# One-hot routing lists in 16 bits with the column innermost, built on VectorE, and the gather list ahead of the scatter list

### Which function is being tuned?

```python
def _moe(x, Wg, W1, b1, W2, b2, W3, b3):
    xt = x.reshape(-1, Hm)                      # 4096 tokens
    gout = xt @ Wg.T
    topv, topi = jax.lax.top_k(gout, K)         # K = 2 of E = 8 experts
    w = jax.nn.softmax(topv, axis=-1)
    comb = jnp.einsum('tke,tk->te', jax.nn.one_hot(topi, E, dtype=x.dtype), w)
    g = jnp.einsum('th,efh->etf', xt, W1) + b1[:, None, :]
    v = jnp.einsum('th,efh->etf', xt, W2) + b2[:, None, :]
    h = jax.nn.silu(g) * v
    eo = jnp.einsum('etf,ehf->eth', h, W3) + b3[:, None, :]
    out = jnp.einsum('eth,te->th', eo, comb)
x = _layernorm(x + _moe(...))
```

### Which lines change?

Both comparisons and the high product move to 16-bit operands, with the eight columns of a block innermost; a widened 16-bit index row (`iota_m`) is made once, earlier. The high product moves to VectorE for all eight columns; GpSimd has none, and ScalarE keeps one operation per block. TensorE reads one column with a step of eight elements. Behind the last block the gather list is made first and has its own semaphore; the experts follow; the gates' places and the scatter list come after the first tile's token remainder.

```diff
--- before.py
+++ after.py
@@ -44,7 +44,6 @@
 MOE_TILES = TOK * TOPK // P + NE - 1
 LIST_COLS = MOE_TILES + 2
 HOT = 8
-POOL_HOT = 5
 DUMP = TOK * TOPK
 GT = 2
 GROUPS = ROWTILES // GT
@@ -288,7 +287,7 @@
         top = view(1, ROWTILES, NE)
         topi = view(1, ROWTILES, NE, dt=U32)
         choice = view(1, TOPK, ROWTILES)
-        lane_hot = view(1, 2, HOT, P, dt=BF16)
+        lane_hot = view(1, 2, P, HOT, dt=BF16)
         used[1] -= 2 * HOT * P // 2
         past = xgT_space[:, 0:LIST_COLS * NE].rearrange("p (t e) -> p t e", e=NE)
         onehot = view(1, TOPK, ROWTILES * NE)
@@ -299,8 +298,10 @@
         cum_a, cum_b = view(1, NE), view(1, NE)
         slot = view(1, TOPK, ROWTILES)
         slot_i, tile_i, lane_i = (view(1, TOPK * ROWTILES, dt=I32) for _ in range(3))
-        tile_f, lane_f = view(1, TOPK * ROWTILES), view(1, TOPK * ROWTILES)
-        tile_hot, code_hot = view(1, 2, HOT, LIST_COLS), view(1, 2, HOT, 2 * LIST_COLS, dt=BF16)
+        tile_f, lane_f = view(1, TOPK * ROWTILES, dt=BF16), view(1, TOPK * ROWTILES, dt=BF16)
+        tile_hot = view(1, 2, LIST_COLS, HOT, dt=BF16)
+        code_hot = [view(1, 2, LIST_COLS, HOT, dt=BF16) for _ in range(2)]
+        iota_m, rowtile_b = view(1, P, HOT, dt=BF16), view(1, ROWTILES, dt=BF16)
         hi_s, code, empty = view(1, LIST_COLS), view(1, LIST_COLS), view(1, LIST_COLS)
         expert_f = view(1, LIST_COLS)
         expert = sb("expert", [P, LIST_COLS], I32)
@@ -346,7 +347,9 @@
         g_ca, g_cq, g_res, g_ve, g_rs, g_n, g_res2 = sem("ctx_added"), sem("ctx_rounded"), sem("x_plus_bias"), sem("var_eps"), sem("rstd"), sem("prob_normed"), sem("x1_plus_bias")
         r_d, r_e, r_pre, r_hot, r_list, r_tab = sem("route_dve"), sem("route_exp"), sem("prefix_mm"), sem("hot_ready"), sem("list_mm"), sem("tables_ready")
         r_gap = sem("logit_gap")
+        r_iota = sem("iota_bf16")
         r_lane, r_tile, r_low, r_high = sem("lane_hot"), sem("tile_hot"), sem("code_low"), sem("code_high")
+        r_gat, r_sca = sem("gather_list"), sem("scatter_list")
         s_sum, s_gate = sem("sum_rows_set"), sem("gates_out")
 
         m_in, m_out = [sem(f"tokens_in{h}") for h in range(ROWBUFS)], [sem(f"rows_out{h}") for h in range(2)]
@@ -750,7 +753,7 @@
                 pe.wait_ge(r_low, c + 1)
                 pe.wait_ge(r_high, c + 1)
                 for m in range(HOT):
-                    last = mm(PS[:, 2, 0:2 * LIST_COLS], lane_hot[:, c % 2, m, :], code_hot[:, c % 2, m, :],
+                    last = mm(PS[:, 2, 0:2 * LIST_COLS].rearrange("p (a b) -> p a b", a=2), lane_hot[:, c % 2, :, m], code_hot[c % 2][:, :, :, m],
                               start=c == 0 and m == 0, stop=(c + 1) * HOT + m == ROWTILES * TOPK + HOT - 1)
                 last.then_inc(r_list, 1)
             for e in range(6, NE):
@@ -968,9 +971,7 @@
                 if c >= 2:
                     act.wait_ge(r_list, c - 1)
                 act.wait_ge(r_tile, c + 1)
-                for m in range(POOL_HOT, HOT):
-                    A(code_hot[:, c % 2, m, LIST_COLS:], tile_hot[:, c % 2, m], ACT.Copy, scale=float((c * HOT + m) % ROWTILES))
-                A(code_hot[:, c % 2, :, 0:LIST_COLS], tile_hot[:, c % 2], ACT.Copy, scale=cst[:, low:low + 1]).then_inc(r_low, 1)
+                A(code_hot[c % 2][:, 0], tile_hot[:, c % 2], ACT.Copy, scale=cst[:, low:low + 1]).then_inc(r_low, 1)
 
 
 
@@ -1319,6 +1320,8 @@
                         best_two(k * n, min((k + 1) * n, ROWTILES - TT))
                     if k == TT - 1:
                         out_mean_var(r)
+                        V.tensor_copy(iota_m, cst[:, C_IOTA:C_IOTA + P].unsqueeze(2).to_broadcast([P, P, HOT])).then_inc(r_iota, 1)
+                        V.tensor_copy(rowtile_b, cst[:, C_CODE:C_CODE + ROWTILES]).then_inc(r_iota, 1)
                         x2_rows(r, 0)
                         x2_rows(r, 1)
 
@@ -1380,37 +1383,46 @@
             done(V.tensor_copy(tile_f, tile_i))
             done(V.tensor_copy(lane_f, lane_i))
 
+            ve.wait_ge(r_iota, 2)
             for c in range(ROWTILES * TOPK // HOT):
                 cols = slice(c * HOT, (c + 1) * HOT)
+                first = c * HOT % ROWTILES
                 if c >= 2:
                     ve.wait_ge(r_list, c - 1)
-                V.tensor_tensor(tile_hot[:, c % 2], cst[:, C_IOTA:C_IOTA + LIST_COLS].unsqueeze(1).to_broadcast([P, HOT, LIST_COLS]),
-                                tile_f[:, cols].unsqueeze(2).to_broadcast([P, HOT, LIST_COLS]), ALU.is_equal).then_inc(r_tile, 1)
-                V.tensor_tensor(lane_hot[:, c % 2], cst[:, C_IOTA:C_IOTA + P].unsqueeze(1).to_broadcast([P, HOT, P]),
-                                lane_f[:, cols].unsqueeze(2).to_broadcast([P, HOT, P]), ALU.is_equal).then_inc(r_lane, 1)
+                V.tensor_tensor(tile_hot[:, c % 2], iota_m[:, 0:LIST_COLS], tile_f[:, cols].unsqueeze(1).to_broadcast([P, LIST_COLS, HOT]),
+                                ALU.is_equal).then_inc(r_tile, 1)
+                V.tensor_tensor(lane_hot[:, c % 2], iota_m, lane_f[:, cols].unsqueeze(1).to_broadcast([P, P, HOT]),
+                                ALU.is_equal).then_inc(r_lane, 1)
+                ve.wait_ge(r_tile, c + 1)
+                V.tensor_tensor(code_hot[c % 2][:, 1], tile_hot[:, c % 2],
+                                rowtile_b[:, first:first + HOT].unsqueeze(1).to_broadcast([P, LIST_COLS, HOT]), ALU.mult).then_inc(r_high, 1)
+
+            ve.wait_ge(r_list, ROWTILES * TOPK // HOT)
+            done(V.tensor_copy(hi_s, PS[:, 2, LIST_COLS:2 * LIST_COLS]))
+            done(V.scalar_tensor_tensor(code, hi_s, float(TOPK * P), PS[:, 2, 0:LIST_COLS], ALU.mult, ALU.add))
+            done(V.tensor_scalar(hi_s, code, -1.0, 0.0, ALU.add, ALU.max))
+            done(V.tensor_copy(code_i, hi_s))
+            V.tensor_scalar(gather_l[:, :].bitcast(I32), code_i, 1, None, ALU.logical_shift_right).then_inc(r_gat, 1)
 
             done(V.tensor_tensor(past, cst[:, C_IOTA:C_IOTA + LIST_COLS].unsqueeze(2).to_broadcast([P, LIST_COLS, NE]),
                                  ca.unsqueeze(1).to_broadcast([P, LIST_COLS, NE]), ALU.is_ge))
             done(V.tensor_reduce(expert_f, past, AX_X, ALU.add))
             done(V.tensor_scalar(expert_f, expert_f, float(NE - 1), None, ALU.min))
-            done(V.tensor_copy(expert[:, :], expert_f))
-
-            ve.wait_ge(r_list, ROWTILES * TOPK // HOT)
-            done(V.tensor_copy(hi_s, PS[:, 2, LIST_COLS:2 * LIST_COLS]))
-            done(V.scalar_tensor_tensor(code, hi_s, float(TOPK * P), PS[:, 2, 0:LIST_COLS], ALU.mult, ALU.add))
-            done(V.tensor_scalar(empty, code, 0.0, cst[:, C_LANE + 1:C_LANE + 2], ALU.is_equal, ALU.mult))
-            done(V.tensor_scalar(hi_s, code, -1.0, 0.0, ALU.add, ALU.max))
-            done(V.tensor_tensor(empty, empty, code, ALU.add))
-            done(V.tensor_scalar(empty, empty, -1.0, None, ALU.add))
-            done(V.tensor_copy(entry_i, empty))
-            V.tensor_scalar(scatter_l[:, :].bitcast(I32), entry_i, 1, None, ALU.logical_shift_right)
-            done(V.tensor_copy(code_i, hi_s))
-            V.tensor_scalar(gather_l[:, :].bitcast(I32), code_i, 1, None, ALU.logical_shift_right).then_inc(r_tab, 1)
-            done(V.tensor_scalar(part_i, code_i, 1, None, ALU.bitwise_and))
-            done(V.tensor_copy(choice_hot[:, :, 1], part_i))
-            done(V.tensor_scalar(choice_hot[:, :, 0], choice_hot[:, :, 1], -1.0, 1.0, ALU.mult, ALU.add))
+            V.tensor_copy(expert[:, :], expert_f).then_inc(r_tab, 1)
             for e in range(NE // 2, NE):
                 w1_rest(e)
+
+            def gate_places():
+                done(V.tensor_scalar(part_i, code_i, 1, None, ALU.bitwise_and))
+                done(V.tensor_copy(choice_hot[:, :, 1], part_i))
+                done(V.tensor_scalar(choice_hot[:, :, 0], choice_hot[:, :, 1], -1.0, 1.0, ALU.mult, ALU.add))
+
+            def scatter_places():
+                done(V.tensor_scalar(empty, code, 0.0, cst[:, C_LANE + 1:C_LANE + 2], ALU.is_equal, ALU.mult))
+                done(V.tensor_tensor(empty, empty, code, ALU.add))
+                done(V.tensor_scalar(empty, empty, -1.0, None, ALU.add))
+                done(V.tensor_copy(entry_i, empty))
+                V.tensor_scalar(scatter_l[:, :].bitcast(I32), entry_i, 1, None, ALU.logical_shift_right).then_inc(r_sca, 1)
 
 
             def expert_of(s):
@@ -1446,9 +1458,12 @@
                 V.scalar_tensor_tensor(yo[:, h, :], b3_b[:, ds(e * DIM, DIM)], slot_gate[:, ds(s, 1)], PS[:, 6, 0:DIM], ALU.mult, ALU.add)\
                  .then_inc(m_yo, 1)
 
+            ve.wait_ge(r_tab, 1)
+            tokens_rest(*tile(0, 0))
+            gate_places()
+            pick_gate(*tile(0, 0))
+            scatter_places()
             ve.wait_ge(s_w3, 16 * 2)
-            pick_gate(*tile(0, 0))
-            tokens_rest(*tile(0, 0))
             gate_bias(*tile(0, 0))
             pick_gate(*tile(0, 1))
             tokens_rest(*tile(0, 1))
```

(13 more changed lines are left out.)

### What does the profiler show before the change?

The page is one execution under the profiler, slowest core; times in us unless marked ns, Lnnn a source line. Parts: engine busy times, 40 slices in busy tenths (PEclk is TensorE's granted clock), DMA queues, the critical chain, the costliest instruction groups (busy, mean ns, idle before and its releaser), DMA issues.

```text
span 1442.6 us, 27326 instructions
## 1 busy us (share of the span) xinstructions
PE 1299.1 (90%) x8200; PEld 925.1 (64%) x8200; DVE 994.0 (69%) x3227; ACT 729.1 (51%) x1923; POOL 592.2 (41%) x846
## 2 busy tenths in 40 slices
PE   5798999899899899899999989986799999999990
PEld 4455676576576576576567656563588888888870
DVE  5698678767767767867867876768655555555554
ACT  2466656656646656656665664746322222222224
POOL 0235425425424524633542542412444544454434
PEclk9699999999999999999999999997899999999995
DMA  8000000000001001000000000066467767767757
GB/s 251 16 8 9 30 31 16 31 31 15 30 13 33 31 1 45 2 29 30 16 30 31 16 2 31 1 219 191 99 147 151 148 150 148 148 150 150 148 116 240
DMA packets 75756, 107.67 MB, mean 75 GB/s; under 512 B 12801, under 2 KB 40961, under 8 KB 75489
## 3 DMA queue, kind: packets, MB, share of 16 engines
q1 hardware_dynamic: 61984, 87.25, 21.5%
q0 software_dynamic: 13632, 18.69, 7.7%
HBM read 83.87 MB, written 22.05 MB: 73 GB/s over the span
## 4 chain that ended last, share of the span: by engine, by line
PE 66%; DVE 15%; ACT 9%; issue 6%; DMA 2%; POOL 0%; SPq 0%; DVEq 0%; ACTq 0%; POOLq 0%
PE PS L773 13%; PE PS L676 10%; PE PS L795 9%; PE PS L660 7%; PE PS L587 6%; ACT arena L867 5%; PE PS L650 4%; DVE arena L1122 4%; PE PS L513 3%; ACT w2H L843 2%; PE PS L576 2%; PE PS L787 2%; PE PS L539 2%; DVE w1H L1131 1%; PE PS L505 1%
## 5 line engine op out<-in xcount | busy, mean ns | idle before, releaser
L1541 POOL TENSOR_SCALAR arena<-arena 128x512 f32<-128x512 f32 (+3 forms) x512 | 276.8, 545 | 422.3 <-DVE arena L1127 419.3
L867 ACT ACTIVATE arena<-arena 128x512 f32<-128x512 f32 (+3 forms) x512 | 285.6, 559 | 172.9 <-DVE arena L1122 169.0
L1122 DVE CUSTOM_DVE_ANT_0 arena<-PS,cst 128x512 f32<-128x512 f32 (+3 forms) x512 | 243.9, 477 | 10.4 <-PE PS L650 10.1
L660 PE MATMUL PS<-cst,arena 128*128 128x128 f32 x1280 | 227.1, 290 | 19.2 <-ACT arena L891 9.0
L660 PEld LDWEIGHTS PS<-cst,arena 128*128 128x128 f32 x1280 | 143.3, 144 | 101.8 <-issue 48.3
L650 PE MATMUL PS<-w2H 64*128 64x512 f32 (+3 forms) x1536 | 191.4, 355 | 15.6 <-DVE arena L1122 13.5
L1573 POOL DMA_INDIRECT sum_rows<-arena,scatter_l x71 | 112.5, 1585 | 182.9 <-DVE arena L1446 168.5
L991 ACT ACTIVATE hT<-PS 128x512 f32<-128x512 f32 x71 | 42.5, 599 | 275.7 <-PE PS L787 275.7
L650 PEld LDWEIGHTS PS<-w2H 64*128 64x128 f32 x1536 | 116.9, 189 | 82.1 <-DVE arena L1122 52.4
L676 PE MATMUL PS<-arena 128*64 128x512 f32 (+3 forms) x1024 | 157.0, 448 | 10.1 <-DVE w2H L1033 7.6
L891 ACT ACTIVATE arena<-PS 128x512 f32<-128x512 f32 (+3 forms) x256 | 110.2, 431 | 109.7 <-PE PS L660 109.6
(11 more groups left out here) (174 smaller groups left out, 2240.4 us busy)
## 6 DMA issues: line engine op xcount, KB each, us to landing
arena<-in_b SPq DMA_DIRECT2D x142, 256.0 KB, 4.4
arena<-in_xT SPq DMA_DIRECT2D x8, 512.0 KB, 4.0
arena<-in_cT SPq DMA_DIRECT2D x8, 512.0 KB, 5.0
arena<-in_x SPq DMA_DIRECT2D x8, 512.0 KB, 3.9
x_rows<-arena SPq DMA_DIRECT2D x8, 512.0 KB, 3.6
sum_rows<-arena SPq DMA_DIRECT2D x8, 512.0 KB, 4.7
arena<-in_W1T SPq DMA_DIRECT2D x1, 4096.0 KB, 24.6
arena<-in_W3T SPq DMA_DIRECT2D x1, 4096.0 KB, 16.5
```

What stands on the lines that cost most here:

```text
L660: last = nc.tensor.transpose(PS[:, 4 + e, j * P:(j + 1) * P], prob[:, u % BUFS, j * P:(j + 1) * P], ident)
L867: A(prob[:, b, 0:n], prob[:, b, 0:n], ACT.Exp, bias=smin[:, b:b + 1], scale=-1.0, accum_out=ssum[:, b:b + 1]).then_inc(a_e, 1)
L1122: V.tensor_tensor_reduce(prob[:, b, 0:n], PS[:, score_bank(r, u), 0:n], cst[:, C_MASK + SEQ - n:C_MASK + SEQ], 1.0, 3.0 * FAR, ALU.add, AL ...
L1541: G.tensor_scalar(prob[:, b, 0:n], prob[:, b, 0:n], sinv[:, b:b + 1], 1.0, ALU.mult, ALU.mult).then_inc(g_n, 1)
```

### What were the times without the change?

| What | Before |
|---|---|
| Median time of three runs | 1446.34 us (1441.09 to 1447.34) |
| The profiled execution: its time, its span | 1444.4 us, 1442.6 us |
| TensorE busy (matmul) | 1299.1 us, 90% |
| VectorE busy | 994.0 us, 69% |
| ScalarE busy, GpSimd busy | 729.1 us, 592.2 us |
| 1005 to 1014 us of the span: VectorE, TensorE busy | 9.00 us, 4.16 us of 9 |
| The same stretch: granted TensorE clock | 0.50 |
| 1040 to 1060 us: TensorE busy, granted clock | 20.00 us of 20, 1.00 |

### What was expected?

TensorE was taken to bound the kernel nearly everywhere, VectorE the list stage. Eight 1.4 us blocks plus the tail start TensorE near 1016.5, not 1025.2: about 8.5 us less, so 1438 us, range 1434.5 to 1445.

### Faster or slower?

The kernel now needs 0.57% less time.

The changed kernel took 1437.47 us, the median of 4 runs (1435.74 to 1437.57), beside 1446.84 us for the kernel before (4 runs, 1441.09 to 1448.06): a ratio of 0.9943 with a 95% interval of 0.9919 to 0.9967. Measured once more in 11 runs, beside 16 of the kernel before, the ratio was 0.9969 (0.9953 to 0.9986): 1437.31 against 1442.39 us. The second figure rests on more runs: about 4.5 us by the ratio, with an interval of 2.0 to 6.8 us (5.1 us between the two medians). Why it differs from the first, the experiments show.

A forecast was written before the change was run, and what follows sets the result against it.

The forecast's parts named there:

- VectorE's three passes: List blocks on VectorE: three 16-bit passes of 0.6, 0.4 and 0.4 us, 1.4 us a block, 11 us for eight.
- TensorE's block: List stage: TensorE's eight products of a block, taken at 1.13 us, so that VectorE sets the pace.
- the rival that costs most: List products: TensorE's step of eight elements doubles its 1.13 us; eight blocks take 18 us, time about 1444; chance 30%.
- The tail: Behind the last block: open products, short operations, `past`, expert table and remainders, with TensorE starting near 1016.5, not 1025.2.
- The open products of the last block: End of the lists: TensorE's products for the last block now stand open, 1.2 us.
- the five short operations: Behind the last block's products: five operations, 1.2 us, giving the gather list at about 1009.5.
- the expert table: Behind the gather list: `past` and the expert table together take 2.4 us.
- the weight remainders: After the expert table: four weight remainders, 4.6 us, whose end lets TensorE transpose the first tokens.
- the place of the widened index row: Ahead of the lists: making the 16-bit index row falls into VectorE's wait for a normalization.
- Nothing given back, nothing added behind: After the lists: the experts run at TensorE's pace and can give nothing back.
- The bound for a tripled block: List stage, strongest way to slower: the step triples TensorE's block to 3.4 us; eight take 27 us, time about 1454 us.

### Why the prediction of 1438 us held, and its sum did not

**The main cause.** Before, VectorE set the pace of the lists with 2.41 us a block. With the new lists (16-bit operands, columns innermost, GpSimd's product moved to VectorE) TensorE sets it with 2.11 us, and eight times 0.3 us are 2.4 us. So TensorE starts the first tile 26.6 instead of 29.1 us after the first comparison of the lists, 2.5 us sooner. With the new lists alone it was 26.9 us, with the new order behind the last block alone 28.7 us: the lists carry most of the gain, the order 0.3 to 0.4 us. The order has one more effect, in the first tile: with the old order TensorE waits there 0.4 to 0.5 us for the second gather of tokens, with the new one it does not.

From there to the first tile's hidden transposes (the end of its gating) the two profiled executions differ by another 1.9 us (6.58 against 8.49 us): TensorE ran the first products at 0.39 instead of 0.63 us each, at a granted clock of 1.00 instead of 0.56, and did not wait for the second gather. That the change brings the quicker clock is not shown. In the kernel with the loaded operand at a step of four, whose lists take as long as the changed kernel's, the clock there was 0.50, and the hidden transposes came 1.8 us sooner than in the kernel before, not 4.4. The longer series of runs measured about 4.5 us (ratio 0.9969, 0.9953 to 0.9986, which is 2.0 to 6.8 us): 2.5 us of it are shown as the stage's, the rest is not settled. Of the 7.0 us between the two profiled spans (1442.6 and 1435.6 us) 2.45 us lie ahead of the lists, in code that the change does not touch but for the index row; the first comparison's 9.4 us (1446.84 to 1437.47) is more than the change is worth.

**VectorE's three passes: right.** The prediction put them at 0.6, 0.4 and 0.4 us, 1.4 us a block, from a one-source 16-bit pass and a 32-bit two-source one. From start to start they took 0.60, 0.37 and 0.38 us, 1.35 us a block where nothing held them up. By the Trainium skill, "VectorE: DVE Perf Modes", "What auto-detection actually checks", a two-source operation with 16-bit operands at step one takes two elements at a time. The trace agrees: 1024 elements took 684 ns in 16 bits and 1212 ns with 32-bit inputs, although the second input is one row of eight read again and again.

Not all of VectorE's gain need come from 16 bits, though, since the change also takes GpSimd's product out of the stage. In the kernel before, the first of the eight tile comparisons ran before GpSimd's first product and took 0.77 us; the other seven started while one ran and took 1.35 us:

```profile
996.08 0.77 DVE L1387 TENSOR_TENSOR arena<-cst,arena 128x584 f32<-128x584 f32 x1
...
996.93 1.71 POOL L1586 TENSOR_TENSOR arena<-arena,cst 128x365 bf16<-128x365 f32 x1 [21.10 <-DVE arena L1387]
```

So up to 0.6 us of a block, an estimate from these two durations, may be due to GpSimd's absence. No run had 32-bit lists without GpSimd's product, so the two are not told apart.

**TensorE's block: wrong, and this is the step that failed.** The sum left TensorE's eight products at 1.13 us a block, so that VectorE would set the pace and the lists would be summed 12 us after the first comparison. They took 2.11 us a block, TensorE became the limit, VectorE waited 0.67 us in each block from the fourth on, and the list was there after 18.7 us. The prediction named this as the rival that costs most, with 30%: TensorE reads its operands at a step of eight elements, and its block about doubles. With the streamed operand at a step of four, and nothing else changed in TensorE's work, a product fell from 443 to 318 ns (310 ns when it lay in one piece), the spacing of products from 0.26 to 0.16 us (0.14), and the list was there after 13.3 us. With the loaded operand at a step of four the product stayed at 440 ns. So the streamed operand's step cost 5.4 us of the expected gain. The Trainium skill, "SBUF — State Buffer", in the note on cachelines under "Door 1: The DMA port swizzle", says that a read which enters a new 16-byte line each time is slower, and also that a step of eight 16-bit elements is free. For the streamed operand the trace agrees with the first and not with the second: eight elements are 16 bytes, a product took 1.4 times and its spacing 1.9 times as long as in one piece.

**The tail: right in its parts.** The open products of the last block, the five short operations, the expert table and the weight remainders were put at 1.2, 1.2, 2.4 and 4.6 us. VectorE's wait behind the last block was 2.78 us, as TensorE's block had nearly doubled; the others took 1.1 (1012.31 to 1013.43), 2.0 (1013.43 to 1015.42) and 4.62 us. That the scatter and gate lists would hide behind the first up-projection came true, and so did the place of the widened index row: its two operations took 0.83 us, and VectorE still waited 1.21 us for the normalization behind them.

**Nothing given back, nothing added behind: right.** The prediction let the experts run at TensorE's pace, whenever they start. From the first tile's hidden transposes to the end it is 408.2 to 409.5 us in all seven traces.

**Why the time came out all the same.** By the rival's own figure, blocks of 2.1 us should have given about 1444 us, 2.3 us less than the 1446.34 us it counts from, and the lists did gain 2.5 us. That the measured median still lay near 1438 us was luck. The forecast took 8.5 us off a median of three runs, 1446.34 us; in two longer series the kernel before had 1445.32 and 1442.39 us. A gain put too large by 6 us, a base too high by up to 4 us, and 1.9 us in the first tile that the sum did not hold met near the number that was written down. The direction was right for the reason given; the size was not. (The bound for a tripled block comes to about 1453 us by the sum that gives 1438, not 1454; the block did not triple.)

**What stays open.** Both traces of the changed kernel have TensorE at its quick level (2.4 GHz) in the attention's last output product and in the first tile, and none of the five other traces does. It was not tried whether this follows from the program or from the run. The mean granted clock of whole runs varied with every kernel, 0.961 to 0.968 in eleven runs of the changed one and 0.957 to 0.967 in 27 of the kernel before, which speaks for the run but does not show it. Among runs with the same mean, 0.965, the changed kernel was still some 4 us faster than the kernel before (1437.03 to 1437.99 against 1440.64 to 1442.73 us); that is a rough figure, since a shorter stretch at the slow clock raises a run's mean by itself.

### What carries over to other kernels?

Turning a layout around for one engine moves the step to the engine that reads it next: put both readers into the sum. Here the columns could have stood innermost in fours, which kept VectorE's passes at 1.35 us a block and TensorE's product at 318 ns and had the lists summed 5.4 us sooner than the changed kernel. And when a change is worth less than the spread of the runs, read it from marks inside the trace, from the first instruction of the changed stage to the first that needs its result.

### What did the runs show of the hardware?

- The streamed operand of a 128 x 146 product in 16 bits, columns 16 bytes apart, took 440 to 443 ns; 8 bytes apart 318 ns, in one piece 310 ns, all at a granted clock of 0.50 to 0.51 (1.2 GHz). Products that follow each other came 0.26, 0.16 and 0.14 us apart. Loading weights at 16 bytes apart took 145 to 147 ns, at 8 bytes 125, in one piece 134: no such cost.
- The same 32-bit comparison of 584 elements (`past`) took 1.35 us in the kernel before, where it started while GpSimd's product ran, and 0.76 us in the kernels where GpSimd had no product then. A two-source comparison of 1024 elements into 16 bits, which started 0.2 us ahead of the same GpSimd product, took 1.21 us, no more than elsewhere (1.22 to 1.25 us). Whether the order of the starts decides this was not tried.
- TensorE's first tile ran at the slow level after it had sat idle for 1.94 to 3.18 us ahead of the token transposes (five traces) and at the quick level after 1.41 and 1.46 us (two traces). The first six products took 2.7 us in the kernel before (granted clock 0.56) and 1.65 us in the changed one (1.00).
